# Half-width value products, one engine for each side job, and another order of loads in a perceiver's first attention

### Which function is being tuned?

```python
q = (layernorm(x) @ Wq + bq) * 32 ** -0.5      # 16 heads of 32
k, v = ctx @ Wk + bk, ctx @ Wv + bv            # ctx: 16 x 512 x 384
attn = softmax(clip(q @ k.T, -CLAMP, CLAMP))
attn = where(any(isnan(attn)), 1 / 512, attn)  # over the whole tensor, all 16 batches
x = x + (attn @ v) @ Wo + bo
x = x + layernorm_g(attention_32_heads(layernorm(x)))
x = x + ffn(layernorm(x))                      # 512 -> 2048 -> 512, fake-quantised weights, LoRA
```

### What was edited?

- The value product of a step: instead of one matmul for each of four chunks with all 128 rows of probabilities against both heads' values (66 columns, half of the result unused), two for each chunk, each with one head's 64 rows against its own 33 columns, into its own half of the partitions. The result is taken from PSUM by one instruction instead of two.
- All copies of transposed probabilities are on ScalarE, all looks at the rest are on VectorE, in seven pairs, each ahead of the step's clamp.
- The mean values: from plain float32 matmuls in steps 10 to 12, transposed in step 13, to split ones in step 3, turned in step 4, in the bank O_ps[1]; the value product of step 4 (in TensorE's step 6) waits for their end.
- The units of the second batch in another order (values and keys mixed), the last in step 11; its context is split in steps 1 and 2.
- Loads: x ahead of the last part of wk, wq ahead of wv, wo behind the second piece of wqkv, wout after step 8's scores, wpj after the last scores.
- 24 instead of 9 keep_warm matmuls at the start; 1 instead of 2 in steps 13 to 15, 2 more behind them; turn_outputs(2) and the bias matmuls earlier.

```diff
-        BESIDE = {0: [6], 1: [7], **{n: [n + 6] for n in range(2, 10)}}
-        SEEN_BESIDE_BY_ACT = {1: (2,), 2: (3,), 3: (4,), 4: (5,), 6: (8,), 7: (9,), 8: (12,), 9: (13,)}
-        SEEN_BESIDE_BY_DVE = {0: 0, 6: 6, 8: 10}
+        UNITS = [(kind, 0, u) for kind in ("keys", "values") for u in range(DC)]
+        UNITS += [("values", 1, 0), ("keys", 1, 0), ("values", 1, 1), ("values", 1, 2), ("keys", 1, 1), ("values", 1, 3), ("keys", 1, 2), ("keys", 1, 3)]
+        BESIDE = {0: 6, 1: 7, 3: 8, 4: 9, 5: 10, 6: 11, 7: 12, 8: 13, 9: 14, 11: 15}
+        SEEN_BESIDE = {0: 0, 1: 2, 3: 4, 5: 6, 6: 8, 8: 10, 10: 12}
+        SPLIT_BESIDE = {1: (0,), 2: (1, 2)}
...
         (SyncE)
-            for i in (1, 2):
-                sp.dma_start(wk_raw[:, :, WK_PARTS[i]], ...)
+            sp.dma_start(wk_raw[:, :, WK_PARTS[1]], ...)
             sp.dma_start(resid[:], a["x"]).then_inc(x_loaded, DMA)
+            sp.dma_start(wk_raw[:, :, WK_PARTS[2]], ...)
             sp.dma_start(col_biases[:], a["col_biases"]).then_inc(cols_loaded, DMA)
+            sp.dma_start(wq[:], a["wq"]).then_inc(wq_loaded, DMA)
             sp.dma_start(wv_raw[:], a["wv"]).then_inc(wv_loaded, DMA)
-            sp.dma_start(wq[:], a["wq"]).then_inc(wq_loaded, DMA)
...
         (ScalarE)
             unit(0)
+            take_norm(0)
             unit(1)
-            take_norm(0)
...
             for n in range(B * PAIRS):
                 exponentials(n)
-                if n > BY_SCALAR:
+                if n >= 1:
                     copy_turned(n - 1)
-                for w in BESIDE.get(n, ()):
-                    unit(w)
-                for i in SEEN_BESIDE_BY_ACT.get(n, ()):
-                    see_rest(i)
+                if n in BESIDE:
+                    unit(BESIDE[n])
+                for c in SPLIT_BESIDE.get(n, ()):
+                    high_context(c)
...
         (VectorE)
             for n in range(N):
                 if n + 1 < N:
                     maximum(n + 1)
-                if 0 < n <= BY_SCALAR:
-                    copy_turned(n - 1)
+                if n in SEEN_BESIDE:
+                    see_rest(SEEN_BESIDE[n])
                 clamp(n)
-                for w in BESIDE.get(n, ()):
-                    unit(w)
-                if n == 0:
-                    (ctl[1], ctxmean)
-                if n in SEEN_BESIDE_BY_DVE:
-                    see_rest(SEEN_BESIDE_BY_DVE[n])
+                for c in SPLIT_BESIDE.get(n, ()):
+                    dve.wait_ge(ctx_high, CC + c + 1)
+                    low(ctl[1][:, c, :], ctx_raw[1][:, c, :], cth[1][:, c, :], ctx_low)
+                if n in BESIDE:
+                    unit(BESIDE[n])
+                if n == 2:
+                    (ctxmean, split in mean_parts; both_parts)
...
-                if n == 12:
+                if n == 4:
                     dve.wait_ge(uniform_summed, 1)
-                    dve.tensor_copy(uniform_rows[:], U[0][0:B, :]).then_inc(uniform_copied, 1)
+                    dve.tensor_copy(uniform_rows[:], O_ps[1][0:2 * B, :]).then_inc(uniform_copied, 1)
+                if n == 5:
+                    dve.wait_ge(uniform_turned, 1)
+                    (uniform, then_inc uniform_ready)
...
         (TensorE)
-            keep_warm(9)
+            keep_warm(24)
...
             def weighted_values(n):
+                if n == 4:
+                    pe.wait_ge(uniform_ready, 1)
...
                 for c in range(SC):
-                    pair = vals[b][:, c].rearrange("p (g e j) d -> p g j e d", g=2, e=2)[:, j // 4, j % 4]
-                    mm = pe.matmul(O_ps[g % 2][:, (j % 4) * 2 * VW:(j % 4 + 1) * 2 * VW], probsT[n % 2][:, c * P:(c + 1) * P], pair,
-                                   start=(c == 0), stop=(c == SC - 1))
+                    for e in range(2):
+                        head = vals[b][:, c].rearrange("p (g e j) d -> p g j e d", g=2, e=2)[:, j // 4, j % 4, e]
+                        mm = pe.matmul(O_ps[g % 2][own(e), (j % 4) * VW:(j % 4 + 1) * VW], probsT[n % 2][:, c * P + e * Q:c * P + (e + 1) * Q], head,
+                                       start=(c == 0), stop=(c == SC - 1))
...
             def uniform_values(c):
-                mm = pe.matmul(U[0][0:B, :], ctxmean[:, c, :], wv_raw[:, c, :], start=(c == 0), stop=(c == CC - 1))
+                for wv in (wvh, wvl):
+                    mm = pe.matmul(O_ps[1][0:2 * B, :], mean_parts[:, c].rearrange("p i b -> p (i b)"), wv[:, c, :], ...)
...
                 if n >= 13:
-                    keep_warm(2, U[1])
+                    keep_warm(1, U[1])
...
-                if 10 <= n < 10 + CC:
-                    uniform_values(n - 10)
+                if n == 3:
+                    for c in range(CC):
+                        uniform_values(c)
+                if n == 4:
+                    turn_uniform()
                 if n == 13:
-                    turn_uniform()
...
+            turn_outputs(2)
+            keep_warm(2, S_ps[0])
             turn_probs(N - 1)
             weighted_values(N - 2)
-            turn_outputs(2)
+            add_bias(0)
             (NaN sum)
             weighted_values(N - 1)
-            for half in range(2):
-                (bias matmul of half)
+            add_bias(1)
```

More of the change, by code:

```diff
@@ L44 @@
 RING = 6
-BY_VECTOR = (0, 6, 10)
 VW = DH + 1
-BY_SCALAR = 10
-NANS = B * PAIRS + RESTS - len(BY_VECTOR)
+NANS = B * PAIRS + RESTS // 2
 QMAX = 127.0
@@ L105, in perceiver @@
         ctxsum, ctxmean, uniform = place("ctxsum", [P, CC, B]), place("ctxmean", [P, CC, B]), place("uniform", [P, DC, B])
+        mean_parts, both_parts = place("mean_parts", [P, CC, 2, B], F32R), place("both_parts", [2 * B, B])
         lowest = place("lowest", [P, 1])
@@ L158, in perceiver @@
         keys = [None, early.place("keys1", [P, PAIRS, S], F32R)]
-        uniform_rows = early.place("uniform_rows", [B, D])
+        uniform_rows = early.place("uniform_rows", [2 * B, D])
         work_at = keep.at
@@ L190, in perceiver @@
         cols_loaded, rows_loaded, rows_copied = sem("cols_loaded"), sem("rows_loaded"), sem("rows_copied")
-        rest_loaded, seen_by_act, seen_by_dve = [sem(f"rest_loaded{i}") for i in range(RING)], sem("seen_by_act"), sem("seen_by_dve")
+        rest_loaded, rest_seen = [sem(f"rest_loaded{i}") for i in range(RING)], sem("rest_seen")
         wqkv_loaded, wout_loaded = [sem(f"wqkv_loaded{i}") for i in range(6)], sem("wout_loaded")
@@ L202, in perceiver @@
         turned, pv_ready, sum_inverted, out_taken = (sem(n) for n in ("turned", "pv_ready", "sum_inverted", "out_taken"))
-        copied_by_dve, copied_by_act = sem("copied_by_dve"), sem("copied_by_act")
+        probs_copied = sem("probs_copied")
         nan_step, nan_summed = sem("nan_step"), sem("nan_summed")
@@ L221, in perceiver @@
         block = st.enter_context(nc.Block())
-        UNITS = [(kind, b, u) for b in range(B) for kind in ("keys", "values") for u in range(DC)]
-        BESIDE = {0: [6], 1: [7], **{n: [n + 6] for n in range(2, 10)}}
-        SEEN_BESIDE_BY_ACT = {1: (2,), 2: (3,), 3: (4,), 4: (5,), 6: (8,), 7: (9,), 8: (12,), 9: (13,)}
-        SEEN_BESIDE_BY_DVE = {0: 0, 6: 6, 8: 10}
+        UNITS = [(kind, 0, u) for kind in ("keys", "values") for u in range(DC)]
[3 more added lines that the diff above has]
+        SPLIT_BESIDE = {1: (0,), 2: (1, 2)}
         WK_PARTS = slice(0, P), slice(P, 2 * P), slice(2 * P, D)
@@ L247, in seen, with buffer @@
         def seen(i):
[L249 to L256, removed]
+            return rest_seen, i // 2 + 1
+        def buffer(i):
+            return rest[(i + 2) % RING]
         def output_half(i):
@@ L302, in _ @@
                 sp.dma_start(ctx_raw[0][:, c, :], a["ctx"][:, 0, c, :]).then_inc(ctx0_loaded[c], DMA)
[L303 to L304 removed]
+            sp.dma_start(wk_raw[:, :, WK_PARTS[1]], a["wk"][:, :, WK_PARTS[1]]).then_inc(wk_loaded[1], DMA)
             sp.dma_start(resid[:], a["x"]).then_inc(x_loaded, DMA)
+            sp.dma_start(wk_raw[:, :, WK_PARTS[2]], a["wk"][:, :, WK_PARTS[2]]).then_inc(wk_loaded[2], DMA)
             sp.dma_start(col_biases[:], a["col_biases"]).then_inc(cols_loaded, DMA)
+            sp.dma_start(wq[:], a["wq"]).then_inc(wq_loaded, DMA)
             sp.dma_start(wv_raw[:], a["wv"]).then_inc(wv_loaded, DMA)
[L308 removed]
             sp.dma_start(ctx_raw[1][:], a["ctx"][:, 1]).then_inc(ctx1_loaded, DMA)
@@ L313, in _ @@
                     sp.wait_ge(*seen(i - RING))
-                sp.dma_start(rest[(i + 2) % RING][:], a["rest"][:, i * REST:(i + 1) * REST]).then_inc(rest_loaded[(i + 2) % RING], DMA)
-                if i == 8:
-                    sp.dma_start(wo[:], a["wo"]).then_inc(wo_loaded, DMA)
+                sp.dma_start(buffer(i)[:], a["rest"][:, i * REST:(i + 1) * REST]).then_inc(rest_loaded[(i + 2) % RING], DMA)
             for piece, last in zip(PIECES, (9, 9, 11, 12, 13, 13)):
                 sp.wait_ge(*seen(last))
-                if last > 10:
```

(115 more changed lines are left out.)

16 lines of the change are left out of this document (3 added, 13 removed).

### Where does the old version spend its time?

One profiled execution on the slowest core, in us unless ns is written; L12 is line 12 of the kernel. 1 busy time (PEld: TensorE's weight loads), 2 busy tenths in 40 slices (PEclk: granted clock), 3 DMA queues, 4 the chain that ended last, 5 costly groups with the idle time before them and its releaser, 6 DMA issues.

```text
span 163.1 us, 2770 instructions; the slowest of 8 cores (159.0 to 163.1 us)
## 1 busy us (share of the span) xinstructions
PE 151.8 (93%) x1064; PEld 124.5 (76%) x1064; DVE 116.0 (71%) x216; ACT 97.6 (60%) x173; POOL 21.9 (13%) x27
## 2 busy tenths in 40 slices
PE   7696899799999999699999999999999999899993
PEld 7454697588888888565997769998647889778992
DVE  0447869899888997574564489835939949999543
ACT  3456759759999881886360041114589899893500
POOL 8201000000000000000000053000824531700000
PEclk9999999999999999999998799999999999999999
DMA  4899999955999979999999999889971000000001
GB/s 111 154 297 346 330 344 328 334 208 167 273 272 323 343 281 294 297 303 344 350 321 338 352 340 346 273 225 354 345 289 57 0 0 0 0 4 0 0 0 64
DMA packets 8884, 36.72 MB, mean 225 GB/s; under 512 B 868, under 2 KB 2404, under 8 KB 7112
## 3 DMA queue, kind: packets, MB, share of 16 engines
q1 hardware_dynamic: 8872, 36.55, 69.3%
HBM read 36.29 MB, written 0.26 MB: 224 GB/s over the span
## 4 chain that ended last, share of the span: by engine, by line
issue 50%; PE 36%; DMA 5%; DVE 4%; SPq 2%; POOL 1%; ACT 0%; POOLq 0%
PE banks L1063 9%; PE banks L1192 5%; DMA resid<-x_dram 5%; PE banks L1169 5%; PE banks L1071 4%; PE banks L1134 4%; DVE stats L583 1%; PE banks L1116 1%; PE banks L1091 1%; PE banks L930 1%; PE banks L1182 1%; PE banks L1104 1%; PE banks L924 1%; POOL rstd L363 1%; SPq L302 1%
## 5 line engine op out<-in xcount | busy, mean ns | idle before, releaser
L363 POOL TENSOR_TENSOR rstd<-variance,power 128x1 f32<-128x1 f32 x4 | 3.3, 821 | 95.9 <-DVE variance L590 95.9
L976 PE MATMUL banks<-vals,probsT 128*128 128x66 f32 x128 | 16.2, 267 | 0.0
L406 ACT ACTIVATE rest<-rest 128x1792 f32<-128x1792 f32 x8 | 13.6, 1703 | 3.2 <-DMA rest<-rest_dram 3.0
L976 PEld LDWEIGHTS banks<-vals,probsT 128*128 128x128 f32 x128 | 15.6, 192 | 0.0
L1063 PE MATMUL banks<-xnT,wqkv 128*128 128x128 f32 x128 | 14.7, 276 | 0.0
L930 PE MATMUL banks<-ones 128*128 128x128 f32 x88 | 13.6, 309 | 1.0 <-DVE ones L624 1.0
L1063 PEld LDWEIGHTS banks<-xnT,wqkv 128*128 128x128 f32 x128 | 14.4, 192 | 0.1
L930 PEld LDWEIGHTS banks<-ones 128*128 128x128 f32 x88 | 12.6, 220 | 2.3 <-issue 1.1
L655 DVE TENSOR_REDUCE rawmax<-banks 128x1 f32<-128x512 f32 x16 | 11.0, 690 | 3.4 <-PE banks L958 3.2
L612 DVE SCALAR_TENSOR_TENSOR keys<-banks,col_biases,keys 64x512 fp32r<-64x512 f32 x16 | 12.0, 750 | 1.9 <-ACT keys L414 1.4
L915 PE MATMUL banks<-cth,wkh 128*128 128x512 f32 x24 | 10.6, 444 | 2.4 <-DVE ctl L604 1.6
(11 more groups left out here) (175 smaller groups left out, 343.8 us busy)
## 6 DMA issues: line engine op xcount, KB each, us to landing
rest<-rest_dram SPq DMA_DIRECT2D x14, 896.0 KB, 13.0
wqkv<-wqkv_dram SPq DMA_DIRECT2D x6, 1024.0 KB, 14.2
wfc_raw<-wfc_dram SPq DMA_DIRECT2D x4, 1024.0 KB, 23.1
wpj_raw<-wpj_dram SPq DMA_DIRECT2D x4, 1024.0 KB, 13.3
wout<-wout_dram SPq DMA_DIRECT2D x1, 2048.0 KB, 26.2
wq<-wq_dram SPq DMA_DIRECT2D x1, 1024.0 KB, 12.3
wo<-wo_dram SPq DMA_DIRECT2D x1, 1024.0 KB, 14.4
ctx_raw<-ctx_dram SPq DMA_DIRECT2D x3, 256.0 KB, 4.8
```

What stands on the lines that cost most here:

```text
L406: act.activation(rest[(i + 2) % RING][:], rest[(i + 2) % RING][:], ACT.Copy, scale=0.0, accum_out=nansum[:, B * PAIRS + k - 1:B * PAIRS + ...
L976: mm = pe.matmul(O_ps[g % 2][:, (j % 4) * 2 * VW:(j % 4 + 1) * 2 * VW], probsT[n % 2][:, c * P:(c + 1) * P], pair, start=(c == 0), stop=(c ...
```

### How long did it take before?

| | before |
|---|---|
| time, median of 3 | 165.77 us (163.98 to 166.48) |
| the profiled execution, its time | 164.88 us |
| its span, slowest core (core 0) | 163.1 us |
| spans of the eight cores | 159.0 to 163.1 us |
| busy PE / PEld / DVE / ACT / POOL | 151.8 / 124.5 / 116.0 / 97.6 / 21.9 us |
| DMA | 36.72 MB, mean 225 GB/s |

### What did the forecast say?

It took TensorE to bound the first attention up to about 65 us, if VectorE keeps up. Gains of 4.5, 1.7, 1.8 and 1 us less 1.5 us gave 7.5 us, discounted a little: 158.8 us (155.0 to 163.0).

### What happened to the run time?

Slower: a run takes 4.7% more time than it did.

| | before | after |
|---|---|---|
| median of 4 runs | 164.97 us | 175.95 us |
| ratio to before | | 1.047 (95% interval 1.039 to 1.055): slower |
| profiled execution, its time | 164.88 us | 172.84 us |
| its spans, eight cores | 159.0 to 163.1 us | 166.0 to 170.3 us |
| busy PE / DVE / ACT, slowest core | 151.8 / 116.0 / 97.6 us | 155.4 / 116.4 / 89.1 us |

A forecast was written before the change was run, and what follows sets the result against it.

The forecast's parts named there:

- TensorE's wait in the fifth step: First attention: TensorE waits for VectorE, which copies the mean row only after a unit of keys; 1.5 us back.
- The mean values: First attention: 3.1 us of plain float32 products become six split ones at 0.23 us each; 1.7 us less.
- The narrow value product: Product of probabilities and values, first attention: 0.82 us becomes 0.55 us, 0.3 us off each of sixteen steps; 4.5 us.
- The start: First matmul on wq waits for its load until 18.53 us; reordered loads bring it about 1.8 us forward.
- Fewer warming products and the bias put earlier: Fewer warming products and an earlier bias, place not given further; together about 1 us won.
- The looks on VectorE: First attention: 2 us looks ahead of the clamp and the fifth step's wait pace it; about 164.5 us, no separate chance.

### Why was the prediction wrong?

It forecast 158.8 us (155.0 to 163.0), faster; the kernel became 4.7% slower. The main cause of the loss is a wait that it had seen and priced far too low. Two gains that it counted on, 4.5 and 1.7 us, did not come either: with the wait removed the kernel still took 1.012 times the time before.

- **TensorE's wait in the fifth step, taken at 1.5 us back.** This is the step that failed. VectorE copies the mean row only after it has made the low part of a unit of keys, for which it first waits for ScalarE; TensorE's next instructions in order need that copy. ScalarE's 1.39 us, VectorE's 1.53 us and the copy's 0.68 us stood one behind the other, so TensorE stood for 3.65 us (46.9 to 50.6 us), and then ran at a granted clock of 0.62 and 0.70 in the next two stretches of 5 us, where 1.2 and 2.4 GHz are mixed. Steps 4 and 5 took 15.2 us instead of 7.8. With that one copy moved ahead of the unit of keys, and nothing else changed, the kernel took 166.04 us, ratio 1.012 instead of 1.047. With the wait left as long but filled with 15 unused products, the clock stayed at 1.00 and the ratio was 1.029: the clock is about half of the price. The prediction gives its 1.5 us without a working, less than half of the standing alone, and has no term for the clock. The Trainium skill (TensorE: Matmul & The Clock Gate, section "Why this matters for your kernels") warns that an idle gap of TensorE between bursts drops its clock; by that rule the step behind the wait is slow too, and the traces agree (a matmul started each 0.42 us, 0.23 us when the wait was filled).
- **The mean values, taken at 1.7 us won.** The products did get shorter (3.1 us before; six split ones at 0.23 us after), but the prediction took the difference of two lengths and did not ask what the two places are worth. In steps 3 and 4, which TensorE paces, they cost their whole length, and the eight small products that turn the row cost another 1.0 us. Without the mean values (and with the copy moved) steps 3 and 4 were 2.3 us shorter, and the kernel took 163.80 us, ratio 0.992 instead of 1.012. In their old place little came free: step 10 took 2.9 us before (on cores that waited for no load) and 3.0 us after, without them, as TensorE now stood there for keys and clamps. Steps 10 to 13 together went from 11.6 us to 13.1 us on the best cores, of which a unit that moved there is 2.07 us, so 0.6 us was won, the narrow products included. A forecast gain of 1.7 us was a loss of about 2 us.
- **The narrow value product, taken at 4.5 us.** The pace per record was about right (16 records in 0.59 us, forecast 0.55), and 0.82 less 0.55 is 0.27 us. In a step with a unit 0.10 us of it is lost again, since the product starts later behind the transposes (0.52 instead of 0.43 us), and 0.13 us was left; only the late steps without a unit gained 0.26 us. Alone in the kernel before it won 2.6 us on the fastest core, but the kernel's time only 0.7 us, ratio 0.996 (0.992 to 0.9998): six of the eight cores stood that much longer for a load of the rest that came no sooner, and five of them then fell to half clock. That is the second step that failed. The prediction read that up to about 65 us TensorE has no idle time (before, it was busy 4.27 and 4.54 of 5 us in the stretches from 25 and 30 us, and throughout only from 35 us), and it took its gain off all sixteen steps, those behind 65 us and their load too. The Trainium skill (TensorEngine Tiling (Array Packing), section "Key Properties") says that a change of tiling mode drains the engine; the gap ahead of the narrow product agrees with it, though no run shows that the drain is its cause.
- **The start, taken at 1.8 us.** The first scores start at 25.1 us instead of 26.3 (medians of the eight cores): 1.2 us, and it was kept. This was not run alone; it is read from the traces.
- **Fewer warming products and the bias put earlier, taken at about 1 us.** Nothing of it shows. With the narrow product alone in the kernel before, step 13 takes 2.66 us and it is 10.1 us from the last scores to the addition to x; after the change they are 2.67 and 10.3 us, on cores that kept the full clock there. This was not run alone either.
- **The looks on VectorE, named as the strongest way to the other side.** With the copy moved, the seven looks of 2.02 us did not pace the steps with a unit (3.75 us, TensorE's own sum). Late in the attention, where a step has little TensorE work, TensorE waited 1.9 us in all for clamps and 2.5 us for keys. Moving the keys earlier won 1.4 us on the cores that kept the full clock; the others fell to half clock, and the kernel's time did not fall (166.29 against 164.60 us). What part of the waits is the looks was not tried.

The sum, by the runs: start 1.2 us and product 0.7 us won; mean values 2.3 us, wait and clock 5.8 us lost: 6.2 us. Measured are 4.7% of 165 us, 7.8 us; no run splits the 1.6 us between. Step by step, from the slowest core before to the slowest after, it reads so: 1.5 us won at the start and 2.2 us in steps 6 to 10, of which 1.6 us in step 9, where the load is no longer waited for; lost 1.0 us in steps 2 and 3, 7.4 us in steps 4 and 5, 2.4 us in steps 11 to 13, where a unit now stands, and 0.2 us behind them. That is 7.3 us, from 92.7 to 100.0 us.

After the copy was moved, two cores had a mean clock of 0.999 and spans of 160.1 and 160.2 us, the others 0.979 to 0.990 and 161.6 to 163.7 us. As the slowest core makes the time, this fall is paid in full. The kernel before pays it too: on its slowest core the granted clock is 0.85 and 0.81 in the two stretches of 5 us from 85 us, and its best cores, at full clock, have 159.0 and 159.5 us.

### What carries over to other kernels?

When work that goes to and fro between engines is put into TensorE's order, the whole chain of what its partner has queued ahead of the answer is the price, and the slower clock that may follow can cost nearly as much again. Put the short copy that TensorE waits for ahead of the long unit that nobody waits for yet, or let other products stand in between. And before counting shorter products as a gain, look whether the step in which they stand is paced by TensorE, and on the slowest core: here the steps that the mean values left hardly became shorter, the ones that they went to became longer by their whole length, and the narrow product's 2.6 us came down to 0.7 us, as most cores met the same load at the same time as before.

### What did the runs show of the hardware?

- One idle time of TensorE (3.65 us, with the full products 3.40 us), behind a stretch at 2.4 GHz, was followed by 3.4 us (cores 0 and 7) or about 7 us (the other six) at 1.2 GHz, worked out from the granted clock of the stretches; the next step was 1.5 to 2.8 us longer on all eight cores. 15 products of 128x128 float32 in it kept the clock at 1.00.
- The clock also fell (0.54 in a stretch of 5 us) where no single wait was over 1.4 us, in the thin last steps of the attention, on six cores and not on the other two of the same run. With the narrow product alone in the kernel before, five cores stood 1.65 to 2.54 us in one piece behind a load, and their granted clock was 0.79 to 0.87 in the stretches of 5 us from 65 and 70 us (on one of them 0.50 in the second); a sixth stood 1.08 us there and stayed at 1.00.
- From full-width transposes to half-width products TensorE lost 0.10 us each time (0.52 us until the product started, 0.43 us with the full product); 16 half-width records took 0.59 us until the next scores, 37 ns each.
- Eight records with weights of 4x128 and a moving side of 4x2 took 0.98 us until the next scores, 0.12 us each, and their weight loads were busy for 0.96 us of it: a product of almost no work cost its weight load.
